# Mamba and channel-mix block on eight cores: order of the out-projection, of the first norm's passes and of one weight load

**Trace summary.** One profiled execution on the slowest core, in us unless ns is written; L12 is line 12 of the kernel. 1 busy time (PEld: TensorE's weight loads), 2 busy tenths in 40 slices (PEclk: granted clock), 3 DMA queues, 4 the chain that ended last, 5 costly groups with the idle time before them and its releaser, 6 DMA issues.

```text
span 3248.2 us, 51371 instructions; the slowest of 8 cores (3220.5 to 3248.2 us)
## 1 busy us (share of the span) xinstructions
PE 2589.4 (80%) x12640; PEld 1269.3 (39%) x12640; DVE 2868.4 (88%) x2956; ACT 2423.7 (75%) x3828; POOL 2695.0 (83%) x1220
## 2 busy tenths in 40 slices
PE   6457767878887888878888888888888888867786
PEld 2112223433443344433443334433444334432365
DVE  5567888899989999899999999999999999988874
ACT  3546765688877887688877888788877888766745
POOL 1678998889888998899989898989889898988850
PEclk9667877999999999999999999999999999977898
DMA  7778766755485555755566555755466555663450
GB/s 152 183 168 166 185 143 181 201 156 167 142 214 177 176 149 162 201 176 161 157 197 185 169 160 161 218 168 173 142 214 176 172 157 163 199 181 114 127 184 27
DMA packets 417841, 544.39 MB, mean 168 GB/s; under 512 B 45937, under 2 KB 334606, under 8 KB 412626
## 3 DMA queue, kind: packets, MB, share of 16 engines
q1 hardware_dynamic: 404690, 513.76, 53.3%
q0 software_dynamic: 12864, 27.34, 6.1%
HBM read 406.31 MB, written 176.69 MB: 179 GB/s over the span
## 4 chain that ended last, share of the span: by engine, by line
DVE 23%; PE 23%; issue 19%; POOL 14%; ACT 11%; DMA 7%; SPq 2%; DVEq 1%; ACTq 0%; POOLq 0%
DVE s_hall L1327 20%; PE p_d L651 14%; POOL s_hb L1526 10%; PE p_Y L651 5%; ACT s_dec L971 4%; POOL s_sp L1517 4%; PE p_e L651 3%; DMA dl_rows<-s_sp 2%; ACT L971 2%; DMA s_wb<-wout_bf 1%; DVE s_mix L1398 1%; DMA s_wx<-wx_bf 1%; SPq L432 1%; DVE s_stat L1375 1%; ACT L1052 1%
## 5 line engine op out<-in xcount | busy, mean ns | idle before, releaser
L1526 POOL TENSOR_TENSOR s_hb<-s_hall,s_brep 128x1024 fp32r<-128x1024 f32 x1024 | 2396.8, 2365 | 318.2 <-DVE s_hall L1327 255.6
L1327 DVE TENSOR_TENSOR_SCAN s_hall<-s_dec,s_state,p_B 128x512 f32<-128x512 f32 x2048 | 2454.8, 1258 | 125.1 <-ACT s_dec L971 62.0
L971 ACT ACTIVATE s_dec<-p_e 128x1024 f32<-128x1024 f32 x1024 | 1045.7, 1021 | 522.3 <-PE p_e L651 496.8
L651 PE MATMUL p_Y<-s_hb,s_sel 128*128 128x512 f32 x2048 | 823.1, 491 | 220.5 <-POOL s_hb L1526 217.5
L651 PE MATMUL p_e<-s_x,s_wx 64*128 64x512 bf16 x2048 | 425.4, 407 | 280.3 <-ACT s_dec L971 210.5
L651 PEld LDWEIGHTS p_Y<-s_hb,s_sel 128*128 128x128 f32 x2048 | 368.4, 209 | 428.4 <-issue 398.0
L651 PEld LDWEIGHTS p_e<-s_x,s_wx 64*128 64x128 bf16 x2048 | 113.6, 93 | 684.2 <-issue 684.2
L1517 POOL TENSOR_TENSOR s_sp<-s_f,s_sp 128x1026 bf16<-128x1026 f32 x128 | 272.4, 2128 | 97.5 <-ACT s_sp L1009 93.2
L651 PE MATMUL p_d<-s_xbf,s_wz 128*128 128x512 bf16 x1024 | 302.2, 397 | 0.7 <-DVE s_mix L1398 0.2
L651 PE MATMUL p_d<-s_xbf,s_win 128*128 128x512 bf16 x896 | 267.7, 403 | 4.3 <-ACT s_u L1045 2.8
L971 ACT ACT_TABLE_LOAD x128 | 164.2, 1283 | 48.0 <-PE p_e L651 43.1
(11 more groups left out here) (126 smaller groups left out, 2753.2 us busy)
## 6 DMA issues: line engine op xcount, KB each, us to landing
s_x<-dl_rows SPq DMA_DIRECT2D x512, 256.0 KB, 4.7
dl_rows<-s_sp SPq DMA_DIRECT2D x128, 512.0 KB, 3.0
dl_rows<-s_sp SPq DMA_DIRECT2D x256, 256.0 KB, 3.5
s_wz<-win_bf SPq DMA_DIRECT2D x128, 256.0 KB, 6.0
s_wx<-wx_bf SPq DMA_DIRECT2D x128, 256.0 KB, 4.9
s_win<-win_bf SPq DMA_DIRECT2D x112, 256.0 KB, 4.3
s_wb<-wout_bf SPq DMA_DIRECT2D x15, 1024.0 KB, 7.8
s_wkb<-wv_bf SPq DMA_DIRECT2D x30, 512.0 KB, 6.1
```

What stands on the lines that cost most here:

```text
L651: return pe.matmul(out, lhsT, rhs, start=first, stop=last, skip_group_check=True)
L971: act.activation(flat(dec_of(P)), p_e[:], AF.Exp).then_inc(a_exp, 1)
L1327: dve.tensor_tensor_scan(out=h_of(g, p)[:, j, :], data0=dec_of(P)[:, j, :], data1=p_B[:], initial=s_state[:, i:i + 1], op0=OP.mult, op1=OP ...
L1526: pool.tensor_tensor(out=s_hb[P % 3][:], in0=h_of(g, p)[:], in1=s_brep[g // KE % 2][:].unsqueeze(1).to_broadcast([128, 2, TC]), op=OP.mult ...
```

**Old kernel.**

| | before |
|---|---|
| median of 3 runs | 3237.9 us (3233.84 to 3241.01) |
| the profiled execution's own time | 3249.79 us |
| its span, slowest core (core 0) | 3248.2 us (all cores 3220.5 to 3248.2) |
| granted TensorE clock, cores | 0.916 to 0.923 |
| TensorE matmul busy | 2589.4 us, 80% |
| VectorE busy | 2868.4 us, 88% |
| ScalarE busy | 2423.7 us, 75% |
| GpSimd busy | 2695.0 us, 83% |
| one chunk (16 tiles) in the middle | 372.2 us |
| VectorE and GpSimd busy in that chunk | 352.14 and 333.78 us |

**Task.**

```python
# per sequence x [4096, 1024]; d_inner 2048, 16 states
xz = x @ in_proj_w.T; u, z = split(xz)
u = silu(causal_depthwise_conv4(u))
dt_in, B = split(u @ x_proj_w.T)            # 1 and 16 columns
delta = softplus(dt_in * dt_w + dt_b); A = -exp(A_param)
h[t] = exp(A * delta[t]) * h[t-1] + delta[t] * B[t]     # the scan, 2048 x 16 states
y[t] = sum_n h[t] * B[t] + u[t] * D
y = (y * silu(z)) @ out_w.T + out_b                     # the out-projection
x = layernorm(x + y)                                    # the first norm
xr, xk = mixes of x[t] and x[t-1]
out = sigmoid(xr @ W_r.T) * (square(relu(xk @ W_k.T)) @ W_v.T)
x = layernorm(x + out)                                  # the second norm
```

**Modification.** The last half quarter of the out-projection (`("out", c - 1, 3, 1)`) moves to the head of tile 4's jobs. TensorE draws 8 units of jobs ahead in tiles 0 to 3 (`lead`). The transfer of the first quarter's weights to `s_wb` is issued in tile 15 instead of tile 0. In tile 4, ScalarE's write-back of the last half quarter stands before the fourth exponential, the two copies of u stand later, and the statistics, mean, variance and reciprocal root of the first norm are all made in tile 4. The four passes of the norm stand behind the first four exponentials of tile 5.

```diff
--- before.py
+++ after.py
@@ -48,6 +48,8 @@
         jobs += [("xp", c + 1)]
     if live(c + 1) and m == 13:
         jobs += [("xb", c + 1)]
+    if behind and m == 4:
+        jobs += [("out", c - 1, 3, 1)]
     if ahead:
         jobs += [("u", c + 1, e), ("u", c + 1, e + 1)]
     if behind and m in (6, 7):
@@ -60,8 +62,6 @@
         jobs += [("r", c - 1, m - 12, 0), ("r", c - 1, m - 12, 1)]
     if ahead:
         jobs += [("conv", c + 1, e), ("conv", c + 1, e + 1)]
-    if behind and m == 4:
-        jobs += [("out", c - 1, 3, 1)]
     if 0 <= c * KE + m + 1 < TILES:
         jobs += [("z", c * KE + m + 1)]
     if behind and m == 0:
@@ -492,15 +492,15 @@
                 w.wait_ge(d_win[e % 2], (c * 8 + e // 2) * 16)
                 sync.dma_start(out=s_win[e % 2][:], in_=win_bf[e]).then_inc(d_win[e % 2], 16)
 
-            def load_out_even(q):
+            def load_out_even(k, q):
                 if q:
-                    w.wait_ge(*full("out", c - 1, 0, 1))
-                elif c >= 2:
-                    w.wait_ge(*full("r", c - 2, 3, 1))
+                    w.wait_ge(*full("out", k, 0, 1))
+                elif k >= 1:
+                    w.wait_ge(*full("r", k - 1, 3, 1))
                 w.wait_ge(d_keep_w, KE * 16)
                 w.wait_ge(d_cast_o, 8 * 16)
-                if wb_v(c - 1, q // 2) > 16:
-                    w.wait_ge(d_wb, wb_v(c - 1, q // 2) - 16)
+                if wb_v(k, q // 2) > 16:
+                    w.wait_ge(d_wb, wb_v(k, q // 2) - 16)
                 sync.dma_start(out=s_wb[:], in_=wout_bf[q]).then_inc(d_wb, 16)
 
             def load_out_odd(q):
@@ -558,7 +558,6 @@
                 rows_in(g + 1, 0)
                 load_wx(g + 1)
             if post and m == 0:
-                load_out_even(0)
                 load_out_odd(1)
             if m == 0 and 0 <= c - 1 < LAST:
                 if c >= 2:
@@ -621,8 +620,10 @@
                                    ).then_inc(d_xm[tb], 16)
             if 0 <= g + 2 < TILES:
                 rows_out(g + 2)
+            if 0 <= c < LAST and m == 15:
+                load_out_even(c, 0)
             if post and m == 1:
-                load_out_even(2)
+                load_out_even(c - 1, 2)
             if post and m == 2:
                 load_out_odd(3)
             if c == NCH and m == 0:
@@ -889,8 +890,11 @@
             mm(p_Y[:], s_dd[g % 2][:], s_u[g // KE % 2][:, g % KE, :], False, True
                ).then_inc(pe_skip, 1)
 
+        def lead(c, m):
+            return 8 if 0 <= c - 1 < LAST and m <= 3 else 0
+
         w.wait_ge(v_pre, 1)
-        run, spent, given, begin, end = dense(), 0, 0, 0, 0
+        run, spent, listed, begin, end = dense(), 0, 0, 0, 0
 
         def upto(share):
             nonlocal spent
@@ -899,10 +903,10 @@
 
         for c, m in SLOTS:
             g = c * KE + m
-            held = UNITS["out"] if m == 0 and live(c - 1) else 0
-            given += units(c, m)
-            begin, end = end, given
-            given -= held
+            held = UNITS["out"] + lead(c, m) if m == 0 and live(c - 1) else 0
+            listed += units(c, m)
+            begin, end = end, listed + lead(c, m)
+            given = end - held
 
             def next_e(k):
                 if 0 <= g * NP + 2 + k < TILES * NP:
@@ -1165,9 +1169,13 @@
             if post and 9 <= m <= 12:
                 k_relu(c - 1, 2 * m - 17)
                 k_square(c - 1, 2 * m - 17)
+            if post and m == 5:
+                norm1(c - 1, 0)
             exp(1)
-            if ahead:
+            if ahead and not (post and m == 4):
                 u_copy(c + 1, 2 * m - 8)
+            if post and m == 5:
+                norm1(c - 1, 1)
             if 0 <= rc < LAST:
                 write_v(rc, rq, 0)
             if live(c + 1) and m == 13:
@@ -1176,14 +1184,18 @@
             if 0 <= rc < LAST:
                 write_v(rc, rq, 1)
             if post and m == 5:
-                rstd(0, c - 1)
+                norm1(c - 1, 2)
             if 0 <= g + 2 < TILES:
                 delta_exp(g + 2)
-            if ahead:
+            if ahead and not (post and m == 4):
                 u_copy(c + 1, 2 * m - 7)
+            if kept and m == 4:
+                write_back(c - 1, 3, 1)
             if live(c + 1) and m == 12:
                 x_dbl(c + 1)
             exp(3)
+            if post and m == 5:
+                norm1(c - 1, 3)
             if 0 <= g + 2 < TILES:
                 delta_ln(g + 2)
                 delta_log_of(g + 2)
@@ -1204,25 +1216,24 @@
             if post and 8 <= m <= 11:
                 k_relu(c - 1, 2 * m - 16)
                 k_square(c - 1, 2 * m - 16)
-            if post and m == 5:
-                norm1(c - 1, 0)
             if kept and m == 1:
                 write_back(c - 1, 0, 0)
+            if ahead and post and m == 4:
+                u_copy(c + 1, 0)
             exp(5)
             if post and m == 5:
                 mix_prev(c - 1)
-            if post and m == 5:
-                norm1(c - 1, 1)
-            if kept and 1 <= m <= 4:
+            if kept and 1 <= m <= 3:
                 write_back(c - 1, m - 1, 1)
+            if ahead and post and m == 4:
+                u_copy(c + 1, 1)
             if live(c + 1) and m == 13:
                 dt_rows(c + 1)
             if m >= 13:
                 silus()
             exp(6)
-            if post and m == 5:
-                norm1(c - 1, 2)
-                norm1(c - 1, 3)
+            if post and m == 4:
+                rstd(0, c - 1)
             if post and m >= 12:
                 r_exp(c - 1, m - 12, 1)
                 r_ln(c - 1, m - 12, 1)
@@ -1425,8 +1436,6 @@
                 gated(rc, rq, 1)
             if on:
                 scans(g, 1)
-            if m == 5 and live(c - 1):
-                mean_var(0, c - 1)
             if early:
                 mixes(c, m, 0, 0)
             if 1 <= g <= TILES:
@@ -1454,13 +1463,15 @@
                 stats(1, rc, rq, 1)
             if m == 0 and live(c - 2):
                 mean_var(1, c - 2)
-            if m == 5 and live(c - 1):
-                mean_scaled(0, c - 1)
             if on:
                 scans(g, 4)
+            if m == 4 and live(c - 1) and c - 1 < LAST:
+                stats(0, c - 1, 3, 1)
             mixes(c, m, 1, 0)
             if on:
                 scans(g, 5)
+            if m == 4 and live(c - 1) and c - 1 < LAST:
+                mean_var(0, c - 1)
             mixes(c, m, 1, 1)
             if m == 0 and live(c - 2):
                 mean_scaled(1, c - 2)
@@ -1468,12 +1479,18 @@
                 residual(oc, oq, 1)
             if on:
                 scans(g, 6)
+            if m == 4 and live(c - 1) and c - 1 < LAST:
+                mean_scaled(0, c - 1)
             if on:
                 scans(g, 7)
             if live(oc):
                 if oq == 0:
                     stats(0, oc, 0, 0)
-                stats(0, oc, oq, 1)
+                if m < 4 or oc == LAST:
+                    stats(0, oc, oq, 1)
+            if m == 4 and c - 1 == LAST:
+                mean_var(0, LAST)
+                mean_scaled(0, LAST)
             if live(c - 1) and m >= 12:
                 gated(c - 1, m - 12, 0)
             if c == 0 and m == 8:
```

**Predicted.** VectorE's scans and GpSimd's multiplies were taken to set the pace in most tiles. With 15 us from the weights' wait, 0 to 3 from tile 4 and 0 from the passes, 3238 - 16 = 3222 us, range 3205 to 3239.

**After the run.** The edit hardly moved the run time (+0.46%).

The changed kernel takes 3257.3 us (median of 9 runs, 3248.6 to 3269.5). Its ratio to the kernel before, timed beside it, is 1.0046 with a 95% interval of 1.0024 to 1.0069: it is slower by about 15 us, where 16 us less had been forecast.

A forecast was written before the change was run, and what follows sets the result against it.

The forecast's parts named there:

- The wait for the first quarter's weights would go: Tile 0: TensorE's wait for the first out-projection quarter's weights, 18.4 us in 7 chunks, ends with the load in tile 15.
- Four fifths of that wait would reach the end, 15 us: Tile 0: of 2.6 us of weight wait a chunk, about four fifths shorten the kernel, 18.4 x 0.8 = 15 us.
- The units drawn ahead would fill room on TensorE and cost nothing: Tiles 0 to 3: eight units drawn ahead fill TensorE's room and take 1.7 us out of tile 4.
- The passes would move within tile 5 at no cost, one or two us lost and as many won: Tile 5: norm passes behind exponentials 0 to 3 delay the fifth exponential, bring the last two sooner; counted as 0.
- The early end of the out-projection in tile 4 would give 0 to 3 us: Tile 4: with 1.7 us of units drawn out, the out-projection ends early, giving 0 to 3 us in all.
- The strongest way to a slower kernel that was named: Passes and late u copies starve scans 3 us in 7 chunks; load contention eats tile 0's gain: about 3249 us.

**Why the prediction was wrong.**

The kernel got slower by 0.46% (0.24 to 0.69), about 15 us (9.3 us by the mean span of a core), because the change brought two new waits that cost more than the one that it took away. The larger comes from the four passes of the first norm, which stand early in tile 5: put back to their old place, the ratio to the kernel before is 0.9961 (0.9917 to 1.0005) and the mean span of a core 15.6 us lower. The smaller comes from x of the second out-projection quarter, which TensorE, drawing its jobs ahead, now wants before it has landed: with x in a free buffer, the ratio is 0.9984 (0.9946 to 1.0021) and the mean span 10.3 us lower. With both mended the kernel takes 0.9966 of the time before (0.9939 to 0.9992), and the mean span is 22.2 us lower than with the change as it was.

The steps, one by one:

- The wait for the first quarter's weights would go. Right. It fell from 18.4 to 1.6 us on core 0.
- Four fifths of that wait would reach the end, 15 us. With the weights issued early and nothing else changed the slowest core took 0.9948 of the time before (0.9909 to 0.9988), about 17 us less, and the interval of 4 to 30 us holds the 15. By the mean span of a core the size was off: the wait was 12.8 us on the mean of the cores (8.0 to 18.9; core 0, which was read, had the second longest), and 5.9 us came back, under half. Tile 0 does not go below 23.0 us, since GpSimd's 2.05 us of idle beside the wait is still 2.03 us without it.
- The units drawn ahead would fill room on TensorE and cost nothing. This step failed. It was priced by TensorE's busy time alone, and what the moved work reads was not asked. The additions of x for the second quarter moved 8 units up, into tile 1. Their x is loaded behind the stores of the chunk before, into the buffer that these still empty, and neither had moved. TensorE waits 10.8 us a core for it in place of 1.7, and TensorE's order holds the exponents behind it. In most chunks of the kernel before, x landed just in time: tile 2 was over 23 us in 2 of 20 chunks, and in 8 of 20 after. In each of these 8 the granted clock fell as well, to 0.52 to 0.78 in the 3 us behind the wait. With only the early weights and the units drawn ahead, the mean span was 23 us above that with the early weights alone; there tile 4, from which 1.7 us were to be taken, took 25.3 us instead of 22.5.
- The passes would move within tile 5 at no cost, one or two us lost and as many won. This step failed, and it was the dearest. The late fifth exponential was foreseen (3 us; against the passes put back it ends 2.4 us later on the mean of 20 chunks), but only the exponentials were counted. On ScalarE two more things stand there, the copy of the scan state and the cast of the rows for GpSimd's split. Both gate other engines: at the end of tile 5 VectorE waited 1.19 us in the chunk that was read, and GpSimd 2.03 us on the mean of 20, where it waits 0.04 with the passes back. Of the gain that was set against it only the last exponential's came, 0.7 us sooner; the one before it was 0.8 us later. With the passes put back behind the fifth, sixth and seventh exponential thirteen scans ran without a break, where seven did with the passes early.
- The early end of the out-projection in tile 4 would give 0 to 3 us. Nothing isolates it. The mean and variance and the scaled means (0.60 and 0.55 us of VectorE) went from tile 5 to tile 4, which moves time rather than saves it: tile 4 takes 1.5 us more, tile 5 1.2 less. With both new waits mended the mean span is 7.0 us below that with the early weights alone (5.6 when each is taken against the kernel before of its own session), and this rest belongs to the new order and the lead together. Which of the two has it stays open, and by the slowest core (0.9966 against 0.9948, with overlapping intervals) it does not show at all.
- The strongest way to a slower kernel that was named had the first half of the truth, the passes starving the scans (3 us a chunk; 15.6 us over 7 chunks is 2.2), and a wrong second half: the sooner load took nothing from the rows' transfers that the time shows. Its sum also takes 10 us off while it says that the gain is eaten; without them it is 3259 us. The wait for x it did not have.

The two causes cost 25.9 us one by one and 22.2 together. The difference is within the scatter of the runs, so whether they share any slack stays open.

On the table loads, which stand right ahead of the passes in tile 5, the Trainium skill (ScalarE: Activation LUTs, "What ACT_TABLE_LOAD costs") gives about 1283 ns for the load and a drain of about 1380 ns beside it. The trace agrees with the first, 1.28 us, and shows no time for a drain: the load at 2105.84 ends at 2107.12, and the exponential starts at 2107.14. The measurement decides, and ScalarE's sum in tile 5 needs 1.28 us for each load, not 2.66.

**What to carry to other kernels.**

When work is moved forward in an engine's fixed order, ask of each operand when it lands, not only whether the engine has room; a load into a buffer that is being stored comes last of all. When passes are slotted in ahead of work on an engine with no gaps, list everything that then stands behind them, small copies and casts too, and who waits for each: a cast of 1.05 us that came late held GpSimd for 2.19 us. Look at the granted clock behind a new wait on TensorE, since a fall there adds to what the wait costs. And read a wait that varies with chance on all cores, not only on the slowest one.

**What the runs showed of the hardware.**

A wait on TensorE passes on to the engines behind it: 1.26 + 1.11 us of TensorE's idle held ScalarE's next exponential by 2.3 us (idle 2.52 us, against 0.20 with x loaded sooner into a free buffer). The Trainium skill (Perfetto Trace Analysis, "Tensor Engine Instruction (MATMUL, LD_WEIGHTS)") says that the ACT, DVE and GpSimd execution queues are strictly first in, first out; these rows agree with it, since nothing that stood behind a waiting instruction ran ahead of it.

It can be dearer than it is long, because the granted clock may fall behind it. In this case five 512-column matmuls of z took 2.32 us, where five of the same took 1.25 us in tile 2 at full clock, and the exponential after the next was 4.0 us late. The windows of tiles 1 and 2 of the changed kernel (us, busy us of each engine with counts, granted clock, DMA share, GB/s), then the stretch around the stop, and the 2.3 us right behind it:

```profile
2007.60:2031.00 23.40, 18.51 (x94) 9.85 (x93) 21.47 (x24) 14.32 (x22) 21.57 (x10) 0.88 0.94 288
2031.00:2055.50 24.50, 22.73 (x135) 12.84 (x134) 21.67 (x24) 16.71 (x24) 20.18 (x10) 0.98 0.57 143
2026.00:2033.00 7.00, 5.89 (x20) 2.57 (x20) 7.00 (x10) 1.50 (x3) 6.98 (x4) 0.76 0.93 282
2028.70:2031.00 2.30, 2.30 (x8) 1.11 (x7) 2.30 (x6) 1.12 (x2) 2.30 (x2) 0.50 1.06 319
```

Right behind the stop the clock was 0.50, the lower of the two levels, 1.2 GHz. With x in a free buffer, the window 2024.00:2031.00 around the same work has 1.00. Over 20 chunks of the changed kernel on cores 0 to 3, the clock fell there in the 8 in which TensorE had waited 2.35 to 3.48 us, and in none of the 12 in which it had waited 0 to 2.1; with x in a free buffer it fell in none of 20. The length of the wait alone does not tell it: with only the early weights and the units drawn ahead it fell behind a wait of 1.53 us too. In the two long chunks of the kernel before, behind waits of 2.80 and 2.64 us, it was 0.57 over 4 us. Tile 1 has 0.86 in the kernel before too (the window 2034.70:2058.70), so not all of the low clock in that tile is the new wait's. The DMA engines were busy 93% in the stretch of the stop; tile 1 moves the most bytes of the chunk's tiles (288 GB/s), and x was wanted there.
